# A graph network's node chain without its last table, with the identity folded into a residual and a new order of its round

## The chip, the cores and the metric
One core of a Trainium2 chip runs the whole kernel as one launch. The metric is device time in microseconds from start to end of one execution. Engines: TensorE (PE, matmuls and transposes), VectorE (DVE), ScalarE (ACT), GpSimd (POOL, here mostly issuing gathers), SyncE (SP, issuing loads and stores).

## The reference
Four residual blocks over 50000 nodes of 128 features and 25000 edges sorted by their target `dst`, each followed by a layer norm without weights:

```python
x = LN(x + L0(x))      # max over incoming messages, then relu(z@W1a + agg@W1b + b1) @ W2 + b2
x = LN(x + L1(x))      # three one-head attention layers (GATv2), relu after each, with self loops
x = LN(x + L2(x))      # mean over incoming edges: concat(agg, x) @ weight.T + bias
x = LN(x + L3(x))      # three 4-head attention layers (GAT); relu after the first two, mean of heads in the third
```

With self loops a node without incoming edges attends to itself alone, so its attention layers are plain products: for such nodes L1 is relu(relu(relu(x@S0 + b)@S1 + b)@S2 + b), L2 is x@Wx + l2, and L3 is relu(relu(x@V1 + b1)@V2 + b2)@V3m + b3, V3m being the mean of the heads' matrices.

## The kernel before, in words
The stages follow each other, with all engines waiting for each other in between (`end_phase`).

1. **setup**: weights and flags.
2. **dense** (lines 93 to 116 and 804 to 963): every node is computed as if it had no incoming edge, in chunks of 512 nodes (CH), five lanes at a time (DL), 100 chunks (NCH, rounded up to a multiple of 5; 98 would hold the 50000 nodes). Beside it POOL builds the maps from nodes to edge slots and fetches the rows of x at the edges' ends (`map_pool`, L793).
3. **first, gat2_0, gat2_1, gat2_2, mean, gat4_0, gat4_1, heads**: the same layers over the edges' slots, 49 chunks of 512 slots (ECH, in groups of 7). They gather the source's row from a table. Table k holds NP node rows, written by dense, and then EP slot rows, written by the edge stage before. The last stage, heads, scatters the corrected rows over `out`.

A lane of dense is a chain of named steps, each on one engine. Each lane has one PSUM bank and one buffer for each name. `t0` transposes z, `f0` evicts it, `m0` multiplies with W1a (L863), `f1` is relu, `r0` a product with W2 by rows, `y0` adds z (L930), `st0 var0 sd0 rs0 out0` normalise (L940, L945, L903, L948, L955) into x1. `t1 f0b r1 xs0` gives table 1, `t2 f1b r2 xs1` table 2, `t3 f0c r3 xs2` table 3; `ya` and `y1` finish L1's residual, and `out1` writes x4, which is table 4. `t4 f1c r4` multiplies x4 with Wx, `y2` adds x4, `out2` writes x5. `t5 f0d r5 p5` gives table 5, `t6 f1d r6 p6` table 6. `t7` and `f0e` (relu with bias vb2) are turned back by `t8` and evicted by `x7` as table 7, `r7` multiplies `f0` with V3m, `y3` adds x5 and `out3` writes the output xo. The steps f, xs, p and x7 are ScalarE's L900 (copy) or L898 (relu with bias).

SP's steps (L835 to L850): one per table stores that lane's buffer once its step is done, `xo` stores `out3`, `z` loads the lane's next x, and `stored` waits until all stores of the lane so far have landed and then raises a semaphore. `xs0` on ScalarE and `out1` on VectorE wait for it, since from there on the lane's buffers are written over.

The order on each engine is fixed ahead. `dense_schedule` lays lane l's chain l/5 of a round later, takes the times modulo the round and sorts them; steps past the round's end belong to the chunk before (late). `dense_rounds` runs that list once without the late steps, 19 times in a loop (`Fori`), and the late steps once more. Each engine works its list off in order and waits at each step for the step it depends on. The order of the edge stages comes from ORDER in the same manner: a period for each chunk and an offset for each step.

Steps of the edge stages that the change touches: in gat4_1 `ct` transposes the gathered and own rows into a bank (L368), `cs` scans them (L1496), `rl` applies relu (L1693), `ps` puts the state (L1501), `rw` transposes back (L363), `re` evicts (L1696) and `st` stores to the next table. In heads `pr` transposes the gathered rows, `ea` subtracts the state (L1822) into buffer A, `sc` computes scores and `rt` transposes A back.

Of the kernel before, what the change touches and what calls it, by code (L numbers as in the profile page):

```python
# [5 lines left out]
I32 = mybir.dt.int32  # L6
# [10 lines left out]
NCH = -(-N // (CH * DL)) * DL  # L17
# [5 lines left out]
DIT = NCH // DL  # L23
# [57 lines left out]
class Pass:  # L81
# [20 lines left out]
    "vector:st3:15 vector:var3:10 scalar:sd3:6 vector:rs3:8 vector:out3:17 sync:xo:0").split()]  # L102
DENSE_ROUND = 589


def dense_schedule(engine):
    steps = []
    for lane in range(DL):
        time = lane * DENSE_ROUND // DL
# [10 lines left out]
def turns_of(period, chain_end, score_steps, chain_steps, combine_steps):  # L120
# [10 lines left out]
    for q, (lo, hi) in enumerate(GROUPS):  # L131
# [38 lines left out]
        "ga:pool:-40 sp:dve:-36 pr:pe:52 ea:act:78 sc:pe:88 ot:pe:-11 oe:act:60 os:sp:73",  # L170
        "ev:act:140 m1:dve:135 mrow:pe:145 m2:dve:153 mcol:pe:168 m3:dve:176 ex:act:215 s1:dve:192 srow:pe:214 "
        "s2:dve:216 scol:pe:242 s3:dve:244 fin:pe:276 fo:act:296",
        "ld:sp:-87 mh:pool:-47 mg:dve:-43 ct:pe:-2 cs:dve:-8 rl:act:26 rw:pe:39 ps:dve:105 re:act:77 st:sp:59"),
# [6 lines left out]
        "ga:pool:-205 sp:dve:-33 pr:pe:32 ea:dve:80 sc:pe:119 rt:pe:148 ra:act:208",  # L180
# [9 lines left out]
def build(nc, a, out, dbg):  # L190
    ctx = ExitStack()
    with ctx:
# [10 lines left out]
        node_row = dram("node_row", [NP, 2], I32)  # L203
        table = [None] + [dram(f"table{i}", [TAB, P]) for i in range(1, 8)]
# [3 lines left out]
        names = "z f0 f1 y x1 xs0 xs1 xs2 x4 p5 p6 x7 xo".split()  # L208
# [24 lines left out]
        grow = sb("grow", [P, NT, 2], I32)  # L233
        first_row = sb("first_row", [P, NT], I32)
# [7 lines left out]
        for i, nm in enumerate("Ws0 W1a W1b W2 Wz Wx gb2_rows ww".split()):  # L242
            mats[nm] = seg[:, i * P:(i + 1) * P]
# [47 lines left out]
        for text, layers, per in (  # L291
# [7 lines left out]
                ("ra rb", ["heads"], ECH), ("hs ha hv hw4", ["heads"], HEADS * ECH)):  # L299
# [100 lines left out]
        node_iota = work[:, 10600:10600 + 2 * NP // P].bitcast(I32).rearrange("p (j o) -> p j o", o=2)  # L400
# [96 lines left out]
        def setup_vector(dve):  # L497
# [174 lines left out]
            link(v.tensor_copy(mats["Wx"][:, :], turned[:, P:2 * P]))  # L672
# [85 lines left out]
        def setup_pool(pool):  # L758
# [7 lines left out]
            g.iota(node_iota, pattern=[[1, NP // P], [0, 2]], base=0, channel_multiplier=NP // P).then_inc(s_iota, 1)  # L766
# [42 lines left out]
        def dense_rounds(eng, engine, step):  # L809

            schedule = dense_schedule(engine)
            assert all(late <= 1 for _, late, _, _ in schedule)
            for _, late, lane, name in schedule:
                if not late:
                    step(name, 0, lane)
            with eng.Fori(0, DIT - 1) as i:
                for _, late, lane, name in schedule:
                    step(name, i if late else i + 1, lane)
            for _, late, lane, name in schedule:
                if late:  # L820
                    step(name, DIT - 1, lane)

        def dense_sync(sp):
            rows_of = {"xs0": ("xs0", table[1]), "xs1": ("xs1", table[2]), "xs2": ("xs2", table[3]), "x4": ("out1", table[4]),
                       "p5": ("p5", table[5]), "p6": ("p6", table[6]), "x7": ("x7", table[7]), "xo": ("out3", out)}

            def step(name, it, l):
                if name == "stored":
                    sp.wait_ge(s_zo[l], it * (16 * 8) + 16)
                    sp.sem_inc(D["stored"].sems[l], 1)  # L830
                elif name == "z":
                    D["y0"].wait(sp, it, l)
# [14 lines left out]
            for l in range(DL):  # L847
                sp.wait_ge(s_zo[l], DIT * 16 * 8 + 16)
                sp.wait_ge(s_z[l], (DIT + 1) * 16)

        def dense_tensor(pe):

            turns = {"t0": ("z", None), "t1": ("x1", "out0"), "t2": ("xs0", "xs0"), "t3": ("xs1", "xs1"), "t4": ("x4", "out1"),
                     "t5": ("x5", "out2"), "t6": ("p5", "p5"), "t7": ("p6", "p6"), "t8": ("f0", "f0e")}
# [29 lines left out]
        def dense_scalar(act):  # L884
# [31 lines left out]
        def dense_vector(dve):  # L916
# [3 lines left out]
            def step(name, it, l):  # L920
                y = d["y"][l]
                if name in ("y0", "y2", "y3"):
                    ready, res = {"y0": ("r0", "z"), "y2": ("r4", "x4"), "y3": ("r7", "x5")}[name]
# [4 lines left out]
                    else:  # L928
                        D["out1" if name == "y2" else "out2"].wait(dve, it, l)
# [7 lines left out]
                elif name.startswith("st"):  # L937
                    D["y" + name[2:]].wait(dve, it, l)
                    for j in range(TILES):
                        ins = v.bn_stats(st[:, l, j, :], y[:, j * P:(j + 1) * P])  # L940
# [8 lines left out]
                else:  # L949
                    n = int(name[3:])  # L950
                    D[f"rs{n}"].wait(dve, it, l)
                    if n == 1:
                        D["stored"].wait(dve, it, l)
                    for j in range(TILES):
                        ins = v.tensor_scalar(d[normed[n]][l][:, j * P:(j + 1) * P], y[:, j * P:(j + 1) * P],  # L955
# [72 lines left out]
        def store_rows(sp, layer, i):  # L1028
            sp.wait_ge(S["re"].sem, S["re"].done(layer, i))
            settle(sp, s_sync)  # L1030
            sp.dma_start(slot_rows(table[TARGET[layer]], chunk_at(layer, i), NP), rows(buf(layer, "O" if "O" in BUFS[layer] else "H", i)))\
# [7 lines left out]
        def gather_rows(pool, layer, i, into):  # L1039
            number, col = SOURCE[layer]  # L1040
            for j in range(TILES):
                t = chunk_at(layer, i) * TILES + j
                pool.indirect_dma_start(rows(into)[:, j, :], None, table[number],  # L1043
                                        bass.IndirectOffsetOnAxis(ap=grow[:, t, col:col + 1], axis=0))\
# [130 lines left out]
        def first_vector(dve, layer):  # L1175
            v = nc.vector

# [461 lines left out]
        def gat4_tensor(pe, layer):  # L1639
            k = GAT4.index(layer)  # L1640

            def step(name, i):
# [61 lines left out]
        def gat4_vector(dve, layer):  # L1704
# [3 lines left out]
            def step(name, i):  # L1708
# [9 lines left out]
                elif name == "cs":  # L1718
                    dve.wait_ge(S["rl"].sem, S["rl"].done(layer, i - 2))
                    combine_scan(dve, layer, i)  # L1720
# [29 lines left out]
        def heads_tensor(pe, layer):  # L1750
            def step(name, i):
# [188 lines left out]
```

## Time and profile before

| | us |
|---|---|
| median of 3 runs | 4891.25 (4890.15 to 4905.48) |
| profiled execution, its own time | 4891.62 |
| its span, first to last instruction | 4889.8 |
| PE, DVE, ACT, POOL busy | 4104.1, 3565.6, 2816.0, 2708.0 |
| mean granted TensorE clock | 0.926 of full |

Busy shares are means over stages with different limits. The stages run one after another, so a stage's length counts in full, and within it the engine or the ring of waits that sets its pace. Loads and stores are counted at SP's issue; the DMA share is that of the 16 DMA engines.

### The profile page before, as it was taken

The page shows a single profiled execution, that of the slowest core. Times are in us where ns is not written, and L with a number is a line of the kernel's source. Part 1 is how long each engine was busy: PE and PEld are TensorE (multiplying, and loading weights), DVE is VectorE, ACT ScalarE, POOL GpSimd, SP SyncE. Part 2 cuts the span into 40 slices and gives each one's busy share as a digit, 9 for nine tenths or more (in the row PEclk, how much of TensorE's full clock was granted, in tenths as well). Part 3 has the DMA queues.
Part 4 walks back from the last instruction along what each step waited for, and adds up shares of the span by engine and source line. Part 5 has one row for each costly group of instructions (what it writes and reads, how often), then busy time and mean ns, then how long its engine had stood idle before and what let it go on. Part 6 is the DMA issues. An engine that isn't in the chain of part 4 may idle for free. (4 is left out here: it accounts for less than half of the span.)

```text
span 4889.8 us, 93505 instructions
## 1 busy us (share of the span) xinstructions
PE 4104.1 (84%) x29228; PEld 3488.7 (71%) x29228; DVE 3565.6 (73%) x10831; ACT 2816.0 (58%) x6796; POOL 2708.0 (55%) x2558
## 2 busy tenths in 40 slices
PE   2699999999999889899789779858788778869997
PEld 1588888888888556577567656647677767769996
DVE  6688888888888444477568569957657647759997
ACT  0466666666666455467647659967633313237776
POOL 0577777777200000276377366537688568647774
PEclk7899999999999899999899899969999879879999
DMA  2455567777544233355424335533345424322221
GB/s 67 162 165 171 171 212 251 258 250 251 200 171 157 87 98 91 89 135 152 117 78 123 103 93 140 143 85 100 91 132 146 128 73 119 109 62 72 69 72 51
DMA packets 688409, 640.71 MB, mean 131 GB/s; under 512 B 78183, under 2 KB 533306, under 8 KB 686977
## 3 DMA queue, kind: packets, MB, share of 16 engines
q1 hardware_dynamic: 604816, 483.69, 31.2%
q0 software_dynamic: 83184, 152.34, 11.9%
q8 instruction: 163, 2.67, 0.2%
q14 instruction: 246, 2.01, 0.1%
HBM read 274.06 MB, written 364.47 MB: 131 GB/s over the span
## 5 line engine op out<-in xcount | busy, mean ns | idle before, releaser
L1043 POOL DMA_INDIRECT work<-table,grow x1372 | 1548.4, 1129 | 1571.9 <-SPq L353 1055.6
L363 PE MATMUL bank<-ident,work 128*128 128x128 f32 x7128 | 1010.5, 281 | 314.0 <-ACT work L1576 54.0
L363 PEld LDWEIGHTS bank<-ident,work 128*128 128x128 f32 x7128 | 825.3, 145 | 405.3 <-issue 111.3
L900 ACT ACTIVATE work<-bank 128x512 f32<-128x512 f32 x1000 | 571.0, 595 | 280.1 <-PE bank L363 162.8
L374 PEld LDWEIGHTS bank<-gS,work 128*128 128x128 f32 x3576 | 466.4, 201 | 136.6 <-ACT work L898 52.2
L374 PE MATMUL bank<-gS,work 128*128 128x128 f32 x3576 | 512.7, 289 | 55.0 <-ACT work L898 30.1
L368 PEld LDWEIGHTS bank<-ident,work 128*128 128x128 f32 x2548 | 326.9, 154 | 237.6 <-issue 214.3
L1496 DVE TENSOR_TENSOR_SCAN work<-same,work,bank 128x512 f32<-128x512 uint8 x258 | 328.9, 1275 | 207.0 <-PE bank L368 166.2
L368 PE MATMUL bank<-ident,work 128*128 128x128 f32 x2548 | 380.3, 296 | 100.9 <-issue 91.4
L793 POOL DMA_INDIRECT work<-in_x,work x392 | 385.4, 983 | 123.6 <-issue 109.7
L955 DVE TENSOR_SCALAR work<-work,mv,rs 128x128 f32<-128x128 f32 x1600 | 452.5, 357 | 1.8
L1054 DVE TENSOR_TENSOR_SCAN work<-same,work 128x512 f32<-128x512 uint8 x343 | 435.8, 1270 | 5.0 <-SPq L353 4.1
L374 PE MATMUL bank<-V,work 128*128 128x128 f32 x2384 | 347.2, 290 | 37.4 <-ACT work L1693 17.0
L940 DVE BATCH_NORM_STATS2 st<-work 128x6 f32<-128x128 f32 x1600 | 339.8, 273 | 16.3 <-issue 14.7
L374 PEld LDWEIGHTS bank<-V,work 128*128 128x128 f32 x2384 | 299.2, 197 | 72.3 <-ACT work L900 30.9
L1517 DVE SCALAR_TENSOR_TENSOR work<-work 128x512 f32<-128x512 f32 x294 | 198.6, 675 | 201.0 <-ACT work L1454 194.3
L930 DVE TENSOR_TENSOR work<-bank,work 128x512 f32<-128x512 f32 x300 | 203.9, 680 | 190.5 <-PE bank L384 122.5
L776 POOL DMA_INDIRECT node_row<-work x196 | 194.2, 991 | 210.5 <-DVEq L353 146.2
L1083 ACT ACTIVATE work<-work,neg_mean,rs 128x128 f32<-128x128 f32 x588 | 241.4, 482 | 63.2 <-DVE neg_mean L1073 63.1
L384 PEld LDWEIGHTS bank<-seg,work 128*128 128x128 f32 x1992 | 270.5, 197 | 9.5
L384 PE MATMUL bank<-seg,work 128*128 128x128 f32 x1992 | 271.6, 281 | 0.0
L1743 POOL DMA_INDIRECT out<-work,first_row x196 | 198.9, 1015 | 98.6 <-issue 53.6
(324 smaller groups left out, 8496.5 us busy)
## 6 DMA issues: line engine op xcount, KB each, us to landing
table<-work SPq DMA_DIRECT2D x1043, 256.0 KB, 2.6
work<-table SPq DMA_DIRECT2D x245, 256.0 KB
work<-own SPq DMA_DIRECT2D x147, 256.0 KB, 2.8
work<-in_x SPq DMA_DIRECT2D x105, 256.0 KB
out<-work SPq DMA_DIRECT2D x100, 256.0 KB
own<-work SPq DMA_DIRECT2D x98, 256.0 KB
work<-table,grow POOLq DMA_INDIRECT x1372, 2.9
work<-in_dst_all SPq DMA_DIRECT2D x8, 1568.5 KB, 7.1
```

The source lines that it names most:

```text
L363: ins = nc.tensor.transpose(dst[:, j * P:(j + 1) * P], src[:, j * P:(j + 1) * P], ident[:, :])
L368: ins = nc.tensor.matmul(dst[:, j * P:(j + 1) * P], src[:, j * P:(j + 1) * P], ident[:, :], start=first and j == 0, stop=last and j == TIL ...
L374: ins = nc.tensor.matmul(dst[:, j * P:(j + 1) * P], src[:, j * P:(j + 1) * P], mat[:, :], start=True, stop=True)
L384: ins = nc.tensor.matmul(dst[:, j * P:(j + 1) * P], src[:, j * P:(j + 1) * P], mat[:, :], start=False, stop=stop and j == TILES - 1)
L793: pool.indirect_dma_start(rows(xring[n])[:, j, :], None, a["x"], bass.IndirectOffsetOnAxis(ap=cols[:, t:t + 1], axis=0)).then_inc(s_xg[n], 16)
L900: ins = nc.scalar.activation(d[buf][l], bank[l][:, :], ACT.Copy)
L940: ins = v.bn_stats(st[:, l, j, :], y[:, j * P:(j + 1) * P])
L955: ins = v.tensor_scalar(d[normed[n]][l][:, j * P:(j + 1) * P], y[:, j * P:(j + 1) * P], mv[:, l, j, 0:1], rs[:, l, j:j + 1], ALU.subtract, ...
L1043: pool.indirect_dma_start(rows(into)[:, j, :], None, table[number], bass.IndirectOffsetOnAxis(ap=grow[:, t, col:col + 1], axis=0))\
L1054: nc.vector.tensor_tensor_scan(piece, same_as_before(layer, i), piece, start, ALU.mult, ALU.add).then_inc(S["sp"].sem, 1)
L1083: ins = nc.scalar.activation(to[:, j * P:(j + 1) * P], src[:, j * P:(j + 1) * P], ACT.Identity, bias=neg_mean[:, n, j:j + 1], scale=rs[:, ...
L1496: v.tensor_tensor_scan(along(layer, into), same_as_before(layer, i), along(layer, bank[4 + i % 2][:, :]), start, ALU.mult, ALU.add).then_i ...
```

## The change
It drops `t8` and `x7` and with them table 7 of the nodes: `r7` uses `f0e` at once. Table 6 gets a second slot part: gat4_1 stores its rows there, now without relu (its `rw` turns buffer V in place of R and waits for `cs`). heads gathers from table 6 with its own indices `grow7`, and a new ScalarE step `er` applies relu with bias vb2 between `pr` and `ea`. `r4` uses Wxi = Wx + identity, so `y2` goes, and `st2` and `out2` read the bank. NCH is 98, so the last round has three lanes. The dense order is given by offsets for each step in place of durations; the turns of gat4_0 are new, the others stay.

```diff
-NCH = -(-N // (CH * DL)) * DL
+NCH = -(-N // CH)
-DIT = NCH // DL
+DIT = -(-NCH // DL)
...
-    "tensor:t0:8 scalar:f0:9 tensor:m0:12 scalar:f1:9 tensor:r0:15 vector:y0:13 "
-    "vector:st0:15 vector:var0:10 scalar:sd0:6 vector:rs0:8 vector:out0:17 sync:z:0 "
...
-DENSE_ROUND = 589
+    "tensor:t0:0 scalar:f0:20 tensor:m0:50 scalar:f1:33 tensor:r0:86 vector:y0:136 vector:st0:141 vector:var0:155 "
+    "scalar:sd0:94 vector:rs0:186 vector:out0:191 sync:z:117 tensor:t1:153 scalar:f0b:140 tensor:r1:169 sync:stored:106 "
+    "scalar:xs0:174 tensor:t2:201 scalar:f1b:184 tensor:r2:218 scalar:xs1:196 sync:xs0:168 tensor:t3:226 scalar:f0c:197 "
+    "tensor:r3:256 scalar:xs2:224 sync:xs1:421 vector:ya:306 vector:y1:307 sync:xs2:126 vector:st1:334 vector:var1:362 "
+    "scalar:sd1:304 vector:rs1:379 vector:out1:393 sync:x4:469 tensor:t4:358 scalar:f1c:335 tensor:r4:373 vector:st2:422 "
+    "vector:var2:425 scalar:sd2:380 vector:rs2:447 vector:out2:461 tensor:t5:443 scalar:f0d:421 tensor:r5:456 scalar:p5:440 "
+    "tensor:t6:481 scalar:f1d:476 tensor:r6:503 scalar:p6:484 sync:p5:629 tensor:t7:517 scalar:f0e:520 sync:p6:596 "
+    "tensor:r7:541 vector:y3:597 vector:st3:619 vector:var3:640 scalar:sd3:570 vector:rs3:648 vector:out3:670 sync:xo:656").split()]
+DENSE_ROUND = 561
...
-        for eng, name, takes in DENSE_STEPS:
+        for eng, name, offset in DENSE_STEPS:
             if eng == engine:
+                time = lane * DENSE_ROUND // DL + int(offset)
                 steps.append((time % DENSE_ROUND, time // DENSE_ROUND, lane, name))
-            time += int(takes)
...
-            with eng.Fori(0, DIT - 1) as i:
+            with eng.Fori(0, DIT - 2) as i:
                 for _, late, lane, name in schedule:
                     step(name, i if late else i + 1, lane)
             for _, late, lane, name in schedule:
-                if late:
+                if late or there(DIT - 1, lane):
+                    step(name, DIT - 2 if late else DIT - 1, lane)
+            for _, late, lane, name in schedule:
+                if late and there(DIT - 1, lane):
                     step(name, DIT - 1, lane)
...
-                    sp.wait_ge(s_zo[l], it * (16 * 8) + 16)
+                    sp.wait_ge(s_zo[l], it * (16 * 7) + 16)
                     sp.sem_inc(D["stored"].sems[l], 1)
...
-                        "r3": ("f0", "f0c", "gS2", None), "r4": ("f1", "f1c", "Wx", "l2"), "r5": ("f0", "f0d", "V1", None),
-                        "r6": ("f1", "f1d", "V2", None), "r7": ("f0", "x7", "V3m", "b3")}
+                        "r3": ("f0", "f0c", "gS2", None), "r4": ("f1", "f1c", "Wxi", "l2"), "r5": ("f0", "f0d", "V1", None),
+                        "r6": ("f1", "f1d", "V2", None), "r7": ("f0", "f0e", "V3m", "b3")}
...
-                    D["y" + name[2:]].wait(dve, it, l)
+                    D["r4" if name == "st2" else "y" + name[2:]].wait(dve, it, l)
+                    of = bank[l][:, :] if name == "st2" else y
...
+                        pe.wait_ge(S["cs"].sem, S["cs"].done(layer, i))
+                        ins = transpose4(buf(layer, "V", i), bank[6 + i % 2])
...
+                elif name == "er":
+                    act.wait_ge(S["pr"].sem, S["pr"].done(layer, i))
+                    act.wait_ge(S["sc"].sem, S["sc"].done(layer, i - 2))
+                    act.wait_ge(S["rt"].sem, S["rt"].done(layer, i - 2))
+                    nc.scalar.activation(buf(layer, "A", i), bank[0][:, :], ACT.Relu, bias=c["vb2"][:, :]).then_inc(S["er"].sem, 1)
...
-                    v.tensor_tensor(buf(layer, "A", i), bank[0][:, :], part(layer, i), ALU.subtract).then_inc(S["ea"].sem, 1)
+                    b = buf(layer, "A", i)
+                    v.tensor_tensor(b, b, part(layer, i), ALU.subtract).then_inc(S["ea"].sem, 1)
```

## Rows read from the trace of the kernel before

**Rows 1.** Stretches of the span: busy us (x instructions) per engine, clock, DMA share, GB/s.

```profile
core 0: us, PE busy (x) PEld busy (x) DVE busy (x) ACT busy (x) POOL busy (x), PEclk, DMA share, GB/s
150.90:1613.50 1462.60, 1355.25 (x10500) 1229.24 (x10500) 1218.24 (x5700) 947.22 (x1901) 847.74 (x882) 0.97 0.60 198
```

**Rows 2.** Line 863, 600 to 900 us: duration ns, first and last start; two records a chunk.

```profile
L863 PEld LDWEIGHTS bank<-work,seg x42: 192/192/193, 609.9 to 893.7; 128*128 128x128 f32 x42
```

**Rows 3.** Timeline, 700 to 716 us: start, us, engine, line, instruction.

```profile
705.65 1.16 PE L374 MATMUL bank<-V,work 128*128 128x128 f32 x8
...
708.40 0.60 PE L363 MATMUL bank<-ident,work 128*128 128x128 f32 x4
...
708.83 0.38 PE L380 MATMUL bank<-bias_b,ones 96*128 96x512 bf16 x1
...
709.05 1.05 PE L384 MATMUL bank<-seg,work 128*128 128x128 f32 x8
...
709.94 0.60 PE L363 MATMUL bank<-ident,work 128*128 128x128 f32 x4
```

**Rows 4.** Stretches of one turn of the loop each.

```profile
700.00:771.00 71.00, 66.73 (x531) 60.75 (x529) 61.33 (x288) 47.64 (x96) 56.36 (x60) 1.00 0.80 259
1300.00:1371.00 71.00, 67.86 (x541) 61.88 (x539) 62.28 (x294) 48.00 (x97) 0.00 (x0) 1.00 0.49 174
```

**Rows 5.** Groups of instructions, 300 to 1500 us: busy us, mean ns, idle before.

```profile
L900 ACT ACTIVATE work<-bank 128x512 f32<-128x512 f32 x848 | 484.1, 595 | 215.7 <-PE bank L363 126.2 <-PE bank L374 80.7 <-issue 0.9
...
L940 DVE BATCH_NORM_STATS2 st<-work 128x6 f32<-128x128 f32 x1356 | 288.0, 273 | 15.0 <-issue 13.9
...
L930 DVE TENSOR_TENSOR work<-bank,work 128x512 f32<-128x512 f32 x255 | 173.3, 679 | 133.3 <-PE bank L384 69.7 <-issue 58.2
...
L898 ACT ACTIVATE work<-bank,c_gb 128x512 f32<-128x512 f32 x170 | 115.7, 680 | 41.2 <-PE bank L363 41.2
...
L933 DVE TENSOR_TENSOR work<-work,seg 128x512 f32<-128x512 f32 x84 | 57.3, 682 | 0.0
```

**Rows 6.** Line 793, whole span: duration ns, first and last start.

```profile
L793 POOL DMA_INDIRECT work<-in_x,work x392: 938/947/1670, 666.1 to 1253.6; - x196
```

**Rows 7.** Waits of VectorE, 300 to 1500 us: total us, times, longest.

```profile
DVE work L930 <- issue: 58.2, 17, 4.6
DVE st L940 <- issue: 13.9, 17, 1.6
```

**Rows 8.** Waits of SP, 300 to 1500 us; these two are all.

```profile
SPq L359 <- ACT work L900: 383.1, 203, 3.7
SPq L359 <- DVE work L955: 358.8, 166, 7.1
```

**Rows 9.** Groups of VectorE in the stage mean: statistics read from PSUM.

```profile
L1060 DVE BATCH_NORM_STATS2 st<-bank 128x6 f32<-128x128 f32 x196 | 43.6, 285 | 26.0 <-PE bank L384 26.0
```

**Rows 10.** Timeline of SP's issues near 704 and 711 us.

```profile
704.19 1.00 SPq L842 DMA_DIRECT2D table<-work  x2
...
711.08 0.33 SPq L842 DMA_DIRECT2D out<-work  x1
711.64 0.33 SPq L842 DMA_DIRECT2D table<-work  x1
```

**Rows 11.** The last store of dense, and the waits for landed stores (L848).

```profile
1613.21 0.33 SPq L842 DMA_DIRECT2D out<-work  x1
...
L848 SPq EVENT_SEMAPHORE  x2: 28/28/28, 1613.6 to 1615.3; - x2
```

**Rows 12.** Timeline of gat4_1's tail.

```profile
4283.34 1.28 DVE L1496 TENSOR_TENSOR_SCAN work<-same,work,bank 128x512 f32<-128x512 uint8 x1 [2.29 <-PE bank L368]
...
4284.66 0.72 ACT L1693 ACTIVATE work<-work,c_vb 128x512 f32<-128x512 f32 x1 [2.52 <-DVE work L1496]
...
4285.43 1.11 PE L363 MATMUL bank<-ident,work 128*128 128x128 f32 x4 [2.23 <-ACT work L1693]
...
4288.39 1.28 DVE L1496 TENSOR_TENSOR_SCAN work<-same,work,bank 128x512 f32<-128x512 uint8 x1 [2.29 <-PE bank L368]
```

**Rows 13.** A stretch of heads; columns as in rows 1.

```profile
4400.00:4860.00 460.00, 426.05 (x3621) 412.70 (x3620) 431.51 (x940) 346.32 (x1058) 327.77 (x326) 0.99 0.23 68
```

More of the change, by code:

```diff
@@ L22 @@
 NP, EP = NCH * CH, ECH * CH
-DIT = NCH // DL
+NRP = -(-NP // P)
+DIT = -(-NCH // DL)
 NT = EP // P
@@ L201, in dram @@
             return nc.dram_tensor(name, shape, dt, kind=kind).ap()
-        node_row = dram("node_row", [NP, 2], I32)
-        table = [None] + [dram(f"table{i}", [TAB, P]) for i in range(1, 8)]
+        node_row = dram("node_row", [NRP * P, 2], I32)
+        table = [None] + [dram(f"table{i}", [TAB, P]) for i in range(1, 6)] + [dram("table6", [TAB + EP, P])]
+        table.append(table[6])
         own = {0: dram("own0", [EP, P]), 1: dram("own1", [EP, P]), 5: dram("own5", [EP, P])}
         staged = dram("staged", [EP, P])
-        names = "z f0 f1 y x1 xs0 xs1 xs2 x4 p5 p6 x7 xo".split()
+        names = "z f0 f1 y x1 xs0 xs1 xs2 x4 p5 p6 xo".split()
         DENSE = len(names) * DL * CH
@@ L233, in build @@
         grow = sb("grow", [P, NT, 2], I32)
+        grow7 = sb("grow7", [P, NT], I32)
         first_row = sb("first_row", [P, NT], I32)
@@ L241, in build @@
         X, U, F_, B_, M_, W_, C_, WS, S_ = [seg[:, i * GW:(i + 1) * GW] for i in range(9)]
-        for i, nm in enumerate("Ws0 W1a W1b W2 Wz Wx gb2_rows ww".split()):
+        for i, nm in enumerate("Ws0 W1a W1b W2 Wz gb2_rows ww".split()):
             mats[nm] = seg[:, i * P:(i + 1) * P]
@@ L812, in dense_rounds, with there @@
             assert all(late <= 1 for _, late, _, _ in schedule)
+            def there(it, lane):
+                return it * DL + lane < NCH
             for _, late, lane, name in schedule:
@@ L824, in dense_sync @@
             rows_of = {"xs0": ("xs0", table[1]), "xs1": ("xs1", table[2]), "xs2": ("xs2", table[3]), "x4": ("out1", table[4]),
-                       "p5": ("p5", table[5]), "p6": ("p6", table[6]), "x7": ("x7", table[7]), "xo": ("out3", out)}
+                       "p5": ("p5", table[5]), "p6": ("p6", table[6]), "xo": ("out3", out)}
             def step(name, it, l):
                 if name == "stored":
-                    sp.wait_ge(s_zo[l], it * (16 * 8) + 16)
+                    sp.wait_ge(s_zo[l], it * (16 * 7) + 16)
                     sp.sem_inc(D["stored"].sems[l], 1)
                 elif name == "z":
+                    if isinstance(it, int) and it == DIT - 1:
+                        return
                     D["y0"].wait(sp, it, l)
@@ L921, in step @@
                 y = d["y"][l]
-                if name in ("y0", "y2", "y3"):
-                    ready, res = {"y0": ("r0", "z"), "y2": ("r4", "x4"), "y3": ("r7", "x5")}[name]
+                if name in ("y0", "y3"):
+                    ready, res = {"y0": ("r0", "z"), "y3": ("r7", "x5")}[name]
                     D[ready].wait(dve, it, l)
@@ L928, in step @@
                     else:
-                        D["out1" if name == "y2" else "out2"].wait(dve, it, l)
+                        D["out2"].wait(dve, it, l)
                     ins = v.tensor_tensor(y, bank[l][:, :], d[res][l], ALU.add)
@@ L1030, in store_rows @@
             settle(sp, s_sync)
-            sp.dma_start(slot_rows(table[TARGET[layer]], chunk_at(layer, i), NP), rows(buf(layer, "O" if "O" in BUFS[layer] else "H", i)))\
+            sp.dma_start(slot_rows(table[TARGET[layer]], chunk_at(layer, i), TAB if layer == "gat4_1" else NP), rows(buf(layer, "O" if "O" in BUFS[layer] else "H", i)))\
               .then_inc(stored.sem(layer, i), 16)
@@ L1042, in gather_rows @@
                 t = chunk_at(layer, i) * TILES + j
-                pool.indirect_dma_start(rows(into)[:, j, :], None, table[number],
-                                        bass.IndirectOffsetOnAxis(ap=grow[:, t, col:col + 1], axis=0))\
+                where = grow7[:, t:t + 1] if layer == "heads" else grow[:, t, col:col + 1]
+                pool.indirect_dma_start(rows(into)[:, j, :], None, table[number][0:TAB + EP if layer == "heads" else TAB, :],
+                                        bass.IndirectOffsetOnAxis(ap=where, axis=0))\
                     .then_inc(gathered.sem(layer, i), 16)
@@ L1176, in first_vector @@
             v = nc.vector
+            link(dve, v.tensor_scalar(grow7[:, :], grow[:, :, 0], float(NP), float(EP), ALU.is_ge, ALU.mult))
+            link(dve, v.tensor_tensor(grow7[:, :], grow7[:, :], grow[:, :, 0], ALU.add))
             def step(name, i):
@@ L1719, in step @@
                     dve.wait_ge(S["rl"].sem, S["rl"].done(layer, i - 2))
+                    if layer == "gat4_1":
+                        dve.wait_ge(S["rw"].sem, S["rw"].done(layer, i - 2))
                     combine_scan(dve, layer, i)
@@ L1756, in step @@
                     pe.wait_ge(gathered.sem(layer, i), gathered.landed(layer, i))
-                    pe.wait_ge(S["ea"].sem, S["ea"].done(layer, i - 1))
+                    pe.wait_ge(S["er"].sem, S["er"].done(layer, i - 1))
                     ins = transpose4(buf(layer, "G", i), bank[0])
```

42 lines of the change are left out of this document (20 added, 22 removed), and 8 rows, old and new, of tables (DENSE_STEPS, moves).

## The prediction
> **What bounds the kernel now.** I read the stretch of the node chain ("dense") first [rows 1]. It runs from 150.9 to 1613.5 us, 1462.6 us or 30% of the span. TensorE is busy 93% of it, VectorE 83%, ScalarE 65%. POOL builds the edge maps beside it and has issued its last fetch of x at 1253.6 us [rows 6], before the chain ends, so the chain's own pace sets the end of the stage. That pace is read from `m0`, which each chunk has once: 21 chunks start from 609.9 to 893.7 us, 20 intervals of 14.19 us [rows 2]. A turn of the loop (5 lanes) is 71 us, 20 turns are 1419 us, and 43 us are fill and drain.
>
> TensorE's floor comes from starts that follow each other without a gap [rows 3]: a group of four transposes takes 0.43 us (708.40 to 708.83), a bias product 0.22, a group of four products 0.89 (709.05 to 709.94), and `m0` moves as many columns as such a group. A chunk has 9, 3, 8 and 1 of them: 3.9 + 0.7 + 7.1 + 0.9 = 12.6 us. VectorE is busy 61 to 62 us of a 71 us turn, 12.3 a chunk [rows 4], and stands still where its loop jumps back, once a turn: (58.2 + 13.9)/17 = 4.2 us [rows 7]. So neither is full: 4.8 us of VectorE's turn are waits that the order makes. SP waits for engines only; no landing DMA is among its waits [rows 8].
>
> **The change part by part.** Dropping `t8` and `x7` takes 0.43 us from TensorE, 0.60 from ScalarE and one store of 256 KB from each chunk; TensorE's floor is 12.2 us. Dropping `y2` takes 0.68 from VectorE [rows 5]. Against it `st2` and `out2` now read PSUM. Statistics from PSUM took 285 ns and from SBUF 273 [rows 5, 9]: 4 x 12 ns = 0.05 us. The normalising subtraction from PSUM has no row. An add with one PSUM operand took 679 ns and one without 682 [rows 5], so I take 0; the other end is 0.3 us a chunk, half of such an add. VectorE goes to 11.7 us a chunk. Two chunks of 100 go, 28 us at the old pace. All of this is gain only if the engines set the pace.
>
> The Trainium skill, "VectorE: DVE Perf Modes", section "The perf-mode tier table (the rule you actually need)", gives a float32 tensor_scalar twice the speed from SBUF (1227 ns for 2048 elements, against 2293 at the single rate, which it says PSUM operands get). No row here shows it. By it `out2` would lose about 0.27 us a chunk, an estimate from that page: 26 us in 98 chunks where VectorE sets the pace.
>
> **The new order** moves SP's list too. Sorting the new offsets gives for SP, around lane 0: `xs2` of lane 4, `x4` of 1, `p6` of 0, `xs0` of 4, `p5` of 0, `xs1` of 2, `xo` of 0, `stored` of 0, `z` of 0, and then the same one lane on. `stored` waits until all seven stores of its lane have landed, and the last of them, `xo`, is now issued directly ahead of it; before, eight items lay between the two. ScalarE's `xs0` waits for `stored`. That closes a ring: `xs2` of lane 4 done, SP works off six more stores, `xo` lands, `stored`, `xs0` of lane 0, then t2, f1b, r2, xs1, t3, f0c, r3 and `xs2` of lane 0. No engine can run ahead of it; a lane step is at least its sum:
> - SP wakes 0.1 us after ScalarE. The six items behind have long been ready (`out3` of lane 0 stands 15 VectorE steps ahead of the `ya` that needs this `xs2`). Consecutive issues start 0.67 and 0.56 us apart [rows 10]: 6 x 0.60 = 3.6 us.
> - `xo` lands. The stage's last store was issued at 1613.21 and SP's wait for it was over at 1615.3 [rows 11]: 2.1 us.
> - `stored` and ScalarE's wake 0.1, `xs0` itself 0.60.
> - From the end of `xs0`: t2 0.60, f1b 0.68, r2 1.16, xs1 0.60, t3 0.60, f0c 0.68, r3 1.16, xs2 0.60 [rows 3, 5] are 6.1, and eight hops of 0.05 (4284.66 + 0.72 to 4285.43 [rows 12]) make 6.5. TensorE's list has r7 of lane 2 ahead of r2, and r5 and t4 ahead of r3, which wait for ScalarE in their turn: 0.4 and 0.2 more, 7.1 us.
>
> Sum: 0.1 + 3.6 + 2.1 + 0.1 + 0.6 + 7.1 = 13.6 us. VectorE fits inside, but for the one step in five with its jump back. From `xs2` through its list up to `out1` (16 of 20 steps, 9.4 us), t4, r3 and `xs2` it is 9.4 + 0.1 + 0.5 + 1.2 + 0.6 = 11.8 us, and with the 4.2 us 16.0. A turn is 4 x 13.6 + 16.0 = 70.4 us, 14.1 a chunk, nearly as before.
>
> From 666 to 1254 us POOL fetches and stores rows of x [rows 6]. There the DMA share is 0.80 at 259 GB/s, against 0.49 at 174 GB/s without it [rows 4]. 174/0.49 is 355 GB/s, 0.74 us for a store; with 0.3 of the engines taken it is 1.05 us. Seven stores issued 0.6 us apart then queue up by 6 x 0.45 = 2.7 us. The old order spreads them, so no row shows this: the landing is between 2.1 and 4.8 us, and I take the middle, 3.5. The step is 15.0 us, a turn 4 x 15.0 + 16.0 = 76, 15.2 a chunk.
>
> Dense stage: 590 us at 15.2 hold 38.8 chunks, the other 59.2 at 14.1 take 835, fill and drain 43: 1468 us, +5. The work saved is not on the ring.
>
> The Trainium skill, "DMA: Bandwidth & Descriptors", section "Anatomy of one DMA — SWDGE (gpsimd) path", gives 2.0 us and bytes/436e9 for a DMA. That is 2.6 us for such a store, 0.5 above the row; by the page the stage would be some 45 us longer.
>
> **The other stages.** In gat4_1 `rw` waits for `cs` in place of `rl`. At its tail a chunk goes round cs, rl, rw, ct, cs in 5.05 us (4283.34 to 4288.39), and rw starts 0.77 us after rl [rows 12]. Seven chunks give -5 us, stalls behind rl elsewhere some more: -7 (0 to -15). gat4_0 gets new turns for the same work, which no row prices: 0, from -12 to +12. In heads ScalarE gets `er`, 49 x 0.68 = 33 us. It is busy 346 of 460 us there, VectorE 432, TensorE 426 [rows 13], so it has room, but pr, er, ea, sc is 0.7 us longer: +5 (0 to +33). The rows stored to the second part of `table6`, the two steps for `grow7` and the dropped copy of `Wx` are under 1 us together.
>
> Sum: 5 - 7 + 5 = +3. The profiled execution took 4891.6 us, 1.8 of them around its span of 4889.8, and the median of the runs is 4891.25, so it stands for them. Forecast 4895 us.
>
> **Rivals.** (A) The ring is looser than summed (stores issued quicker, or landing while others are issued) and engines set the pace. Then the old turn of 71 us loses what VectorE loses, 5 x 0.63 = 3.1 us: 67.9, 13.6 a chunk, 98 x 13.6 + 43 = 1376, -87, 4803 us; if half of the 4.8 us of waits go too, 13.1 a chunk, 4754. For it: every engine has less to do. Against it: the ring holds whatever the engines do. (B) The slower side: a step's stores queue behind each other and POOL's. With the upper landing of 4.8 us the step is 16.3 for 590 us, and with 0.5 us more elsewhere 14.6. 36.2 and 61.8 chunks: 590 + 902 + 43 = 1535, +72, 4962 us. It decides from a mean step of 1419/98 = 14.5 us. (C) ScalarE becomes the late one in heads and gat4_0's turns do harm: +33 + 12 - 7 + 5, 4935 us. That the steps named do go is plain from the code.
>
> **How the numbers follow.** A measurement of this kernel can tell about 0.3%, 15 us. Forecast 0.42, its own range 4840 to 4940: 0.12 of it faster, 0.18 no change, 0.12 slower. A 0.30, faster. B 0.18 and C 0.10, slower. Faster 0.42, within 0.3% 0.18, slower 0.40. The range leaves out the lower part of A and the upper part of B: 4775 to 4970.
>
> **What would show it.** The m0 interval: by the forecast 14.1 us after 1254 and about 15 from 666 to 1254, by A 13.6 in both. SP: 98 waits of 2 us and more for landed stores, and ScalarE's L900 (`xs0`) waiting for SP. VectorE's idle time grows though it has less to do. gat4_1's tail goes from 5.05 to 4.3 us a chunk. In heads no engine waits for ScalarE more than before. The prediction is wrong if SP has no wait for stores: then the ring never bound, and A holds.

## The result, and the profile after

| us | before | changed | forecast (stages: difference) |
|---|---|---|---|
| median | 4896.35 (4890.15 to 4905.48, 4 runs) | 5045.97 (5037.03 to 5065.32, 4 runs) | 4895 |
| ratio | | 1.031 (1.027 to 1.035) | 1.00 |
| span of the profiled execution | 4889.8 | 5051.3 | |
| dense | 1464.6 | 1642.5 | +5 |
| gat4_0, gat4_1, heads | 402.3, 387.1, 559.9 | 402.7, 379.2, 564.0 | 0, -7, +5 |

Each stage ends with a wait of all engines; a stage's length here runs from VectorE's arrival at one such wait to its arrival at the next. The loss is 3.1%, and dense alone makes +178 of the span's +161.5. The stage "first" shows 14 us less, but it was left as it was, and over the kernels below that leave it alone it reads anything from 402 to 423: scatter.

Line numbers move: L900 is now L912 (ScalarE's plain evictions, `xs0` among them), L842 is L853 (stores), L863 is L875 (`m0`), `stored` is L839, the fetch of z L848. L362 (before: L359) is the helper line in which SP waits for a step. The whole stage and the two turns of [rows 1] and [rows 4], in the changed kernel:

```profile
core 0: us, PE busy (x) PEld busy (x) DVE busy (x) ACT busy (x) POOL busy (x), PEclk, DMA share, GB/s
145.80:1792.00 1646.20, 1358.23 (x9898) 1251.79 (x9898) 1174.33 (x5491) 888.94 (x1766) 840.20 (x882) 0.91 0.48 157
700.00:771.00 71.00, 57.13 (x400) 53.25 (x399) 46.99 (x223) 35.79 (x72) 56.33 (x60) 0.88 0.65 207
1300.00:1371.00 71.00, 61.80 (x474) 56.87 (x473) 56.17 (x267) 41.52 (x84) 0.00 (x0) 0.95 0.40 144
```

In the turn near 700 TensorE went from 67 to 57 us of work, VectorE from 61 to 47, ScalarE from 48 to 36. No engine is near full, and the DMA engines are less busy too. Something makes them all wait. The waits from 300 to 1500 us name it, where VectorE's and SP's lists of [rows 7, 8] held nothing of the kind (total us, times, longest):

```profile
ACT work L912 <- SPq L839: 271.1, 69, 5.5
PEld bank L366 <- ACT work L912: 222.1, 71, 4.7
PE bank L366 <- ACT work L912: 208.7, 71, 4.5
DVE work L942 <- PE bank L387: 197.8, 69, 5.4
```

ScalarE waits for `stored`, 69 times and 3.9 us each; TensorE waits for that ScalarE step, VectorE for TensorE. SP's own waits over the whole span, where [rows 8] had engines only:

```profile
SPq L362 <- ACT work L912: 811.2, 99, 14.0
SPq L839 <- DMA out<-work: 284.4, 93, 4.7
```

93 waits for the landing of `out`, one a chunk, and 99 for `xs2`: in dense SP waits for hardly anything but one of the two. This is the ring of the prediction. The rate at which it turns is the distance of `m0` (two records a chunk; first and last start), here in three stretches of the changed kernel:

```profile
L875 PEld LDWEIGHTS bank<-work,seg x50: 190/191/192, 256.1 to 662.5; 128*128 128x128 f32 x50
L875 PEld LDWEIGHTS bank<-work,seg x66: 190/191/192, 679.4 to 1254.7; 128*128 128x128 f32 x66
L875 PEld LDWEIGHTS bank<-work,seg x66: 190/191/192, 1254.6 to 1731.4; 128*128 128x128 f32 x66
```

The 9th chunk starts at 256.1 (before: 255.9), so the fill is untouched. Then 25 chunks at (679.4 - 256.1)/25 = 16.9 us, 32 at (1254.7 - 679.4)/32 = 18.0, and 32 at (1731.4 - 1254.6)/32 = 14.9. The forecast had 14.1, 15.2, 14.1. Before, the same two rows at the ends of the stage were

```profile
L863 PEld LDWEIGHTS bank<-work,seg x60: 191/192/193, 255.9 to 665.9; 128*128 128x128 f32 x60
L863 PEld LDWEIGHTS bank<-work,seg x44: 192/192/192, 1251.9 to 1542.7; 128*128 128x128 f32 x44
```

which is (1542.7 - 255.9)/91 = 14.14 us a chunk. The loss is 89 x (16.58 - 14.14) = 217 us, less 28 for two chunks and some 11 of a shorter drain.

SP's timeline shows each turn of the ring: six stores from the one that `xs2` sets free, then `xo`, then the fetch of z, which follows the end of the wait at `stored` by 0.4 us, once a turn (where SP's loop jumps back) by 0.9, 0.5 on the mean. First a step beside POOL's fetches, then two after them (start, us, instruction):

```profile
716.06 3.54 SPq L853 DMA_DIRECT2D table<-work  x6
```

```profile
1359.30 3.09 SPq L853 DMA_DIRECT2D table<-work  x6
1362.57 0.51 SPq L853 DMA_DIRECT2D out<-work  x1
1365.82 0.35 SPq L848 DMA_DIRECT2D work<-in_x  x1
1373.49 3.08 SPq L853 DMA_DIRECT2D table<-work  x6
1376.74 0.51 SPq L853 DMA_DIRECT2D out<-work  x1
1379.98 0.35 SPq L848 DMA_DIRECT2D work<-in_x  x1
```

From 1359.30: 3.27 us until `xo` is issued, 3.25 until z is, 7.67 until the next `xs2` has set SP free, 14.19 in all; in this stretch three steps of five are like that and two take 15.4 to 16.7. Beside POOL, from 716.06, `xo` follows at 719.76 and z at 724.71, the next `xs2` store at 733.30: 3.70, 4.95 and 8.59. Means of all the whole steps of a stretch, cut in the same three parts (the forecast's terms cut alike: landing and 0.5 to the fetch; the rest with a fifth of the step that holds VectorE's jump back):

| us | issues | landing + 0.5 | chain | step |
|---|---|---|---|---|
| forecast, alone | 3.6 | 2.6 | 7.9 | 14.1 |
| 1300 to 1600, 19 steps | 3.45 | 3.52 | 8.10 | 15.1 |
| forecast, beside x fetches | 3.6 | 4.0 | 7.6 | 15.2 |
| 700 to 1200, 27 steps | 4.00 | 4.71 | 9.28 | 18.0 |
| 250 to 500, 13 steps | 3.64 | 4.56 | 9.03 | 17.2 |

The chain is longer where the waits are. This is the step ahead of the one at 716, from `stored` on, in the changed kernel's timeline (idle time and its releaser in brackets):

```profile
705.39 0.60 ACT L912 ACTIVATE work<-bank 128x512 f32<-128x512 f32 x1 [5.19 <-SPq L839]
...
706.04 1.12 PE L366 MATMUL bank<-ident,work 128*128 128x128 f32 x4 [4.20 <-ACT work L912]
...
707.38 1.92 PE L387 MATMUL bank<-V3m,work 128*128 128x128 f32 x8
...
709.08 1.92 PE L377 MATMUL bank<-gS,work 128*128 128x128 f32 x8
...
712.80 1.06 PE L377 MATMUL bank<-V,work 128*128 128x128 f32 x8
```

After 4.2 us without work TensorE's transposes take 1.12 in place of 0.60 us and its products 1.92 in place of 1.06, nearly the ratio of the two levels, 2.4 and 1.2 GHz; from 712.80 on they are back. The granted clock of that turn is 0.88 where [rows 4] had 1.00. The slow products sit on the ring.

### The profile page after: what moved, and what is told of

It reads as the page before. It is cut to its first block and busy times, and to the rows that moved or that the text cites. A ratio compares the mean times of both kernels' runs of the same rounds, so it can differ in the third digit from the quotient of the medians.

```text
span 5051.3 us, 91264 instructions
## 1 busy us (share of the span) xinstructions
PE 4092.4 (81%) x28626; PEld 3498.5 (69%) x28626; DVE 3526.8 (70%) x10620; ACT 2783.1 (55%) x6709; POOL 2707.7 (54%) x2558
## 5 line engine op out<-in xcount | busy, mean ns | idle before, releaser
L366 PEld LDWEIGHTS bank<-ident,work 128*128 128x128 f32 x6664 | 791.3, 148 | 626.6 <-ACT work L912 279.9
L912 ACT ACTIVATE work<-bank 128x512 f32<-128x512 f32 x882 | 507.7, 595 | 637.8 <-SPq L839 339.2
L377 PE MATMUL bank<-gS,work 128*128 128x128 f32 x3528 | 531.4, 300 | 28.3 <-ACT work L1490 23.4
L377 PEld LDWEIGHTS bank<-gS,work 128*128 128x128 f32 x3528 | 489.6, 215 | 43.1 <-ACT work L1490 32.6
L371 PEld LDWEIGHTS bank<-ident,work 128*128 128x128 f32 x2548 | 323.5, 152 | 239.6 <-issue 212.5
L795 POOL DMA_INDIRECT work<-in_x,work x392 | 379.2, 967 | 123.1 <-issue 116.7
L377 PE MATMUL bank<-V,work 128*128 128x128 f32 x2352 | 328.1, 284 | 21.5 <-ACT work L1713 17.7
L969 DVE TENSOR_SCALAR work<-work,mv,rs 128x128 f32<-128x128 f32 x1176 | 325.5, 351 | 3.7
L942 DVE TENSOR_TENSOR work<-bank,work 128x512 f32<-128x512 f32 x196 | 134.6, 687 | 262.6 <-PE bank L387 262.6
L778 POOL DMA_INDIRECT node_row<-work x196 | 194.2, 991 | 209.4 <-DVEq L356 144.5
L1829 ACT ACTIVATE work<-work,alc 128x128 f32<-128x128 f32 x784 | 243.5, 390 | 16.4 <-PE bank L366 15.2
L953 DVE BATCH_NORM_STATS2 st<-work 128x6 f32<-128x128 f32 x1176 | 252.1, 278 | 0.2
L1362 PE MATMUL bank<-work,attp 128*32 128x128 f32 x1176 | 228.3, 276 | 12.8 <-DVE work L1534 9.7
```

Of the source, the lines that this page charges most:

```text
L366: ins = nc.tensor.transpose(dst[:, j * P:(j + 1) * P], src[:, j * P:(j + 1) * P], ident[:, :])
L371: ins = nc.tensor.matmul(dst[:, j * P:(j + 1) * P], src[:, j * P:(j + 1) * P], ident[:, :], start=first and j == 0, stop=last and j == TIL ...
L377: ins = nc.tensor.matmul(dst[:, j * P:(j + 1) * P], src[:, j * P:(j + 1) * P], mat[:, :], start=True, stop=True)
L795: pool.indirect_dma_start(rows(xring[n])[:, j, :], None, a["x"], bass.IndirectOffsetOnAxis(ap=cols[:, t:t + 1], axis=0)).then_inc(s_xg[n], 16)
L912: ins = nc.scalar.activation(d[buf][l], bank[l][:, :], ACT.Copy)
L953: ins = v.bn_stats(st[:, l, j, :], of[:, j * P:(j + 1) * P])
```

## The experiments

Theory: SP's list closes a ring through the landing of `xo`, which sets the pace. Rivals: the new order of the compute engines is itself worse; or POOL's traffic is the cause and the list only shows it. Each ratio is against the kernel before, run beside it.

**Open the ring, and leave the compute order alone.** Only SP's offsets are changed: `stored` 114 units behind `xo`, the stores spread.

```diff
-sync:z:117 sync:stored:106 sync:xs0:168 sync:xs1:421 sync:xs2:126 sync:x4:469 sync:p5:629 sync:p6:596 sync:xo:656
+sync:z:110 sync:stored:195 sync:xs0:215 sync:xs1:237 sync:xs2:265 sync:x4:365 sync:p5:480 sync:p6:525 sync:xo:642
```

> The changed kernel with new offsets for SP's steps alone: each store at the time its data is made, xo of a lane right after out3, stored of that lane a whole lane step later (SP list: eight items between xo and stored, as before the change). Compute lists are untouched. Ring theory (xs2, six issues, landing of xo, stored, xs0, the chain to xs2): the ring is gone and engines set the pace, 13.6 us a lane step in place of 15 to 17.7, dense about 1376 us in place of 1640, the kernel about 4780 us (4740 to 4840); SP has no wait for a landed store. Rival (the new order of TensorE, ScalarE and VectorE, or their reads of PSUM, are what is slow): it stays above 5000 us, and VectorE and TensorE keep their long waits.

4764.86 us, ratio 0.973 (0.969 to 0.976). Dense is 1339.4 us. SP has no wait for a landing left from 700 to 1200 us:

```profile
SPq L362 <- ACT work L912: 269.4, 179, 3.3
SPq L362 <- DVE work L942: 42.0, 37, 4.2
SPq L362 <- DVE work L969: 12.3, 23, 1.3
```

Nine numbers of SP's list are worth 303 us of dense. POOL's traffic is the same, so it isn't the cause by itself.

**Close the ring in the kernel before.** Its compute order and all its steps, with SP's items at the changed kernel's places (`x7` put ahead of `xo`).

```diff
+SYNC_AT = {"z": 117, "stored": 106, "xs0": 168, "xs1": 421, "xs2": 126,
+           "x4": 469, "p5": 629, "p6": 596, "x7": 602, "xo": 656}
...
+            for name, offset in SYNC_AT.items():
+                time = lane * 561 // DL + offset
```

> The kernel before with its SP list alone laid as in the changed kernel (xo of a lane directly ahead of stored of that lane, both behind the wait for xs2 of the lane before; x7 right after p6). Ring theory: the ring is the same with one more store in it (0.6 us), so the lane step goes from 14.2 to some 15.5 to 18 us and the kernel to 5050 to 5200 us. Rival (compute order): within 1% of the kernel before, 4890 us.

5301.12 us, ratio 1.083 (1.079 to 1.086), dense 1870.8. SP's waits from 700 to 1200 us:

```profile
SPq L368 <- ACT work L909: 240.9, 25, 10.6
SPq L839 <- DMA out<-work: 89.8, 24, 4.8
```

The same two waits, 24 steps in 500 us: 4.8 of issues, 5.0 of landing, 10.3 of chain, 20 us a step. The list alone does the harm. Its size is above the 5050 to 5200 expected: one store more is on this ring, and the chain takes 10.3 us where `xs0` to `xs2` stand elsewhere among ScalarE's steps. Why this chain is so long was not tried.

**The removals with the old order.** The changed kernel with the durations of before less `t8`, `x7` and `y2`, a round of 558.

```diff
-    "tensor:t0:0 scalar:f0:20 tensor:m0:50 scalar:f1:33 tensor:r0:86 vector:y0:136 vector:st0:141 vector:var0:155 "
+    "tensor:t0:8 scalar:f0:9 tensor:m0:12 scalar:f1:9 tensor:r0:15 vector:y0:13 "
...
-DENSE_ROUND = 561
+DENSE_ROUND = 558
```

> The changed kernel with all its removals (t8, x7, y2, table 7, two chunks) but with the old chain of durations for the order of dense, less the three steps, round 558. Ring theory: stored is far from xo again, nothing binds but engines; old turn less what VectorE loses, 13.6 us a lane step, about 4790 us (4750 to 4850), close to e1. Rival (PSUM reads or the removals themselves cost): near 4890 us or above.

4765.65 us, ratio 0.974 (0.971 to 0.976), dense 1341.5: the same as with the new compute order and spread stores. At that spread the new compute order is worth nothing and costs nothing, so the rival that blames it is out.

**Move `xo` ahead in SP's list.**

```diff
-"... sync:xo:656"
+"... sync:xo:571"
```

> The changed kernel with one number changed: SP's xo from 656 to 571, which puts the store of xo of a lane just ahead of the wait for xs2 of the lane before, so that it is issued and lands while SP waits there; stored stays where it is, behind xs2 and five issues. Ring theory: the ring loses the landing (2.1 us, 3 to 4.5 in the loop) and one issue: its sum is 11 us, below the engines' pace, so about as fast as e1 (4740 to 4850 us). If the six issues and the wait for xs2 were what holds ScalarE, and not the landing, it stays above 4950 us.

4898.19 us, ratio 1.001 (0.999 to 1.003), dense 1457.2: missed. SP's waits from 700 to 1200 us:

```profile
SPq L362 <- ACT work L912: 238.1, 33, 10.3
SPq L839 <- DMA table<-work: 88.6, 33, 4.3
```

`stored` waits for all stores of its lane, and `p5` of that lane stands two items ahead of it. The ring now closes through `p5`, four issues behind `xs2` in place of six. I had looked at `xo` alone. The step fell from 18.0 to 15.3 us.

**Keep TensorE at work in the wait.** Twelve products of the identity with itself, into a bank that dense doesn't use, ahead of `t2`'s wait for `xs0`.

```diff
+if name == "t2":
+    for _ in range(12):
+        nc.tensor.matmul(bank[7][:, 0:P], ident[:, :], ident[:, :], start=True, stop=True)
```

> The changed kernel with 12 more products of two identities ahead of t2's wait for xs0, in each lane step, into a bank that dense doesn't use (2.6 us of TensorE at full clock, result unused). They fill the wait in which TensorE stood still for 2 to 4 us and after which its granted clock was low and a product group took 1.92 us. Clock theory: the ring's chain from xs0 to xs2 goes back from 10.4 us to about 7.7 in the stretch with POOL's fetches; 35 to 40 lane steps get 2 us shorter and the rest some 0.5: dense 1640 to about 1550 us, kernel about 4950. Rival (the slow chain is only the queue of work that had waited, the clock costs nothing): the same 5040 us or, with the filling in the way, up to 5150.

5004.41 us, ratio 1.023 (1.020 to 1.027), against 1.031. Right in direction, half in size. From 700 to 1200 us:

```profile
core 0: us, PE busy (x) PEld busy (x) DVE busy (x) ACT busy (x) POOL busy (x), PEclk, DMA share, GB/s
700.00:1200.00 500.00, 467.27 (x3798) 435.52 (x3797) 362.74 (x1700) 275.39 (x551) 392.34 (x419) 0.99 0.66 214
```

The clock is 0.99, against 0.88 without the added products. Issues 3.95, landing 4.93, chain 7.64: a step of 16.5 in place of 18.0, and the chain is back at the forecast's 7.6. A product with `V3m` takes 280 ns on the mean in place of 393. Dense is 1577.0, 65 us less. So the clock is worth 1.5 us a step here and in the map phase (17.2 to 15.7). From 1300 us on, where waits are shorter, it is worth nothing: 15.1 both times.

**Take POOL's traffic away.** Its loop over x's rows (`fetch_pool` here) moved behind dense; run once, for the pace alone.

```diff
 end_phase(pool)
+fetch_pool(pool)
+end_phase(pool)
```

> The changed kernel with POOL's fetch of the rows of x moved behind the dense stage (one more meeting of all engines), so that the chain's stores have the DMA engines to themselves. The kernel as a whole gets longer by the fetch, some 590 us less what dense gains. Contention theory: the interval of m0 between 700 and 1250 us is 15 us as it was after 1300 us, in place of 17.7, and SP's waits for landed stores are 3 us and not 4.5; dense 1640 to about 1530 us. Rival (the interval of 17.7 has another cause than POOL's transfers): 17.7 stays.

5551.82 us, since 995 us of fetches and of "first" now follow dense. The pace is what was asked for. The changed kernel, and this one:

```profile
700.00:1200.00 500.00, 398.88 (x2792) 371.87 (x2791) 329.60 (x1549) 249.71 (x498) 391.33 (x418) 0.88 0.63 204
```

```profile
700.00:1200.00 500.00, 435.76 (x3354) 400.72 (x3353) 396.62 (x1866) 299.97 (x598) 0.00 (x0) 0.96 0.39 141
```

Issues 3.43, landing 3.54, chain 8.00, a step of 15.0, nearly as in the late stretch of the changed kernel (15.1). POOL's x traffic lengthens all three parts, by 0.6, 1.2 and 1.3. From 250 to 500 us nothing changed (17.4 a step, landing and 0.5 are 4.61): there POOL still scatters and fetches the maps, and I had not counted that phase as traffic.

**A list tuned by hand.** From the first experiment, `stored` earlier.

```diff
-sync:z:110 sync:stored:195
+sync:z:118 sync:stored:160
```

> e1 with SP's stored moved from 195 to 160 and z from 110 to 118. In e1 ScalarE still waited 1.0 us a lane step for SP before xs0, as stored stood behind other stores. Theory: that wait was on the path of some steps; without it dense 1339 to 1280 to 1330 us, kernel 4700 to 4765. Rival: it was slack, the same 4765 us within 0.3%. If stored is now so early that the landing binds again, it is slower than e1.

4726.79 us, ratio 0.967 (0.964 to 0.971), dense 1303.9, 13.0 us a chunk from 700 to 1200:

```profile
L875 PEld LDWEIGHTS bank<-work,seg x76: 190/191/192, 711.9 to 1193.3; 128*128 128x128 f32 x76
...
700.00:1200.00 500.00, 478.94 (x3891) 446.53 (x3890) 455.40 (x2160) 349.80 (x692) 391.69 (x422) 1.00 0.77 250
```

TensorE is at work 96% of the time and VectorE 91%. In ScalarE's waits `stored` no longer occurs, where the first experiment still had 38 of 1.0 us. This is 37 us of dense below the old order, and there ScalarE waited for `stored` only 3 times, 1.5 us in all, so with a fitting SP list the new compute order does bring something.

**Put `y2` back** (and `Wx`, and statistics and normalisation from SBUF) into that kernel.

```diff
-"r4": ("f1", "f1c", "Wxi", "l2")
+"r4": ("f1", "f1c", "Wx", "l2")
...
-vector:st2:422
+vector:y2:421 vector:st2:422
```

> e7 with one part of the change undone: r4 with Wx, the sum y2 on VectorE back, statistics and normalisation of that layer read from SBUF and not from PSUM. VectorE gets 0.68 us a chunk more and 0.3 less (the PSUM read of out2: four took 1.37 us against 1.09): +0.4 x 98 = 39 us if VectorE sets the pace, and one more hop in the lane's chain. Expected 20 to 60 us above e7. If only TensorE sets the pace: the same as e7.

4786.94 us, ratio 0.979 (0.976 to 0.982): 60 us slower, 50 of them in dense, where 39 had been computed from VectorE's work alone. The folded identity brings at least what was computed once VectorE and TensorE set the pace.

**A short burst, with `stored` still directly behind `xo`**, but both early in the round.

```diff
-sync:stored:106 sync:p5:629 sync:p6:596 sync:xo:656
+sync:stored:18 sync:p5:566 sync:p6:564 sync:xo:577
```

> The changed kernel with four of SP's offsets changed (p6 564, p5 566, xo 577, stored 18): p5 and p6 go ahead of the wait for xs2, and xo and stored directly behind xs2, so x4, xs0 and xs1 come after stored. The ring stays closed (xs2, one store, xo, its landing, stored, xs0), but five of its six issues ahead of xo are gone, and nearly nothing is queued ahead of xo. Ring theory: the step loses 5 x 0.6 us of issues and about 1 us of landing: 15.0 to about 11 in the stretch without POOL's transfers and 18 to 13 with them, so engines set the pace nearly everywhere: dense 1300 to 1380 us, kernel 4720 to 4810. If the landing alone was what counted, as its longest single term, the step falls by 1 us only and the kernel stays above 4900.

4712.59 us, ratio 0.967 (0.963 to 0.972), dense 1305.6; the kernel is a little below the 4720 to 4810 expected. SP's waits from 700 to 1200 us, and ScalarE's for `stored`:

```profile
SPq L362 <- ACT work L912: 192.2, 39, 10.0
SPq L839 <- DMA out<-work: 106.2, 38, 3.5
...
ACT work L912 <- SPq L839: 5.5, 14, 0.7
```

SP still waits 2.8 us for every landing, yet ScalarE waits for `stored` only 14 times, 0.4 us each. The wait alone costs nothing here: dense is as long as with the tuned list. What cost was its place on a ring with six issues ahead of it and `xs0` close behind it.

This kernel also shows `xo` with one store issued shortly ahead of it in place of six. Beside the x fetches, and with POOL silent:

```profile
909.02 0.33 SPq L853 DMA_DIRECT2D out<-work  x1
912.39 1.93 SPq L853 DMA_DIRECT2D table<-work  x4
...
1366.80 0.33 SPq L853 DMA_DIRECT2D out<-work  x1
1369.25 1.93 SPq L853 DMA_DIRECT2D table<-work  x4
```

The store that follows is issued 0.2 us after the wait for `xo` is over. From the issue of `xo` to the end of that wait the mean is 3.2 us from 700 to 1200 us (39 steps, the changed kernel: 4.2) and 2.4 us from 1300 us on (10 steps, the changed kernel: 3.0).

**Two chunks fewer, alone**, in the kernel before.

```diff
-NCH = -(-N // (CH * DL)) * DL
+NCH = -(-N // CH)
...
```

> The kernel before with one part of the change: 98 chunks in place of 100, the last round with three lanes, the loop one turn shorter. Theory: two chunks of 14.19 us at the old pace, -28 us, 4860 us (4850 to 4875). Rival: the empty chunks lay in the drain, where lanes run one by one, and cost less: -10 us or nothing.

4852.08 us against 4880.14: -28, ratio 0.9945 (0.9925 to 0.9964).

**`rw` of gat4_1 waits for `rl` again**, in the tuned kernel.

```diff
+pe.wait_ge(S["rl"].sem, S["rl"].done(layer, i))
 pe.wait_ge(S["cs"].sem, S["cs"].done(layer, i))
```

> e7 with the wait of gat4_1's rw for rl put back beside that for cs (the transpose still reads V). Theory: gat4_1 gets the 8 us back that it lost by the change, 5 of them in its tail, where the round goes from about 4.3 to 5.05 us a chunk: kernel +8 us over e7 (4727), all of it in gat4_1. Rival: the 8 us come from elsewhere (other phase of the engines' order), gat4_1 unchanged.

4734.05 us, ratio 0.970 (0.965 to 0.975); gat4_1 is 385.9 against 379.4. Over all kernels here it is 377.5 to 380.3 without that wait and 385.1 to 387.1 with it. (The medians of the whole kernels, 4734 and 4727, lie within the scatter of the runs.)

## Why the prediction was wrong, by its own steps

- **The ring** was right in place and members: `xs2`, six issues, `xo`, `stored`, `xs0`. What was said to show it did: 93 waits for landed stores, ScalarE's wait for SP, VectorE idle though it has less to do. The first two experiments show that it is the cause.
- **The landing** is the term that failed first. 2.1 us came from the stage's last store [rows 11], which lands with nothing behind it and few stores ahead. On the ring `xo` has six stores of 256 KB issued 0.6 us apart ahead of it, and took 3.5 - 0.5 = 3.0 us with POOL silent, 4.2 beside the x fetches where 3.5 was taken from a range of 2.1 to 4.8, and 4.1 beside the map phase, where 2.1 was taken. The "alone" value applied nowhere. With one store ahead (the short burst) it was 2.4 and 3.2, so the burst ahead goes with 0.6 to 1.0 us of it; that kernel's order differs in other places too, so this price was not tried by itself.
- **The clock** had no term. The chain was summed from durations at full clock [rows 3]. With waits of 4 us TensorE ran part of each chain at 1.2 GHz, +1.5 us a step before 1254 us (the filling experiment).
- **The issues**: 3.6 was right alone (3.45) and 0.4 short beside POOL.
- **The late steps.** The forecast had one step of five at 16.0, where VectorE's loop jumps back; with POOL silent two of five take 15.4 to 16.7. What makes the second one late was not tried.
- Sum, with measured steps in place of the forecast's: 32 x (18.0 - 15.2) + 25 x (16.9 - 14.1) + 32 x (14.9 - 14.1) = 90 + 70 + 26 = 186 us. The forecast's 1468 had 38.8 chunks beside the x fetches; with 32 it is 1468 - 6.8 x 1.1 = 1460, and with the 186 it is 1646, against 1642.5.
- **Rival B** named this side and its mechanism, from a mean step of 14.5 us; the mean was 16.6. Its 4962 was too low by the map phase and the clock, which it lacked as well. Its upper end bounded one term of three.
- **Rival A** (engines set the pace, 13.6 to 13.1 a chunk) is what the work saved is worth without the ring: 13.3 with the spread list, 13.0 with the tuned one, where 4803 to 4754 was computed and 4765 and 4727 measured. "The work saved is not on the ring" fits: the engines idle more though they have less to do, and between the changed kernel and the one with the short burst, which differ in four of SP's places, lie 1642.5 - 1305.6 = 337 us of dense.
- **`out2` from PSUM** was taken at 0. The groups of VectorE from 300 to 1500 us:

```profile
L969 DVE TENSOR_SCALAR work<-work,mv,rs 128x128 f32<-128x128 f32 x852 | 235.9, 353 | 2.6
...
L969 DVE TENSOR_SCALAR work<-bank,mv,rs 128x128 f32<-128x128 f32 x283 | 96.7, 404 | 52.8 <-issue 50.7
```

  96.7/283 = 0.342 us of busy time against 235.9/852 = 0.277, so 0.26 us for the four of a chunk. The estimate from the Trainium skill, "VectorE: DVE Perf Modes", section "The perf-mode tier table (the rule you actually need)", was 0.27, and the trace agrees with it; the add from PSUM that I went by [rows 5] was the wrong neighbour. It didn't change this result. The other estimate, a landing of 2.6 us by 2.0 us and bytes/436e9 (the Trainium skill, "DMA: Bandwidth & Descriptors", section "Anatomy of one DMA — SWDGE (gpsimd) path"), is nearer than my 2.1, but that section is on DMAs issued by GpSimd, and these stores are SP's. The means on the ring, 3.0 to 4.2, are above both; the short burst's 2.4 with POOL silent lies between them.
- **The other stages** came as computed: gat4_1 -7.9 (-7), heads +4.1 (+5), gat4_0 +0.4 (0), two chunks -28 (-28); so rival C did not come. One sign failed: in heads VectorE now waits 29 us for `er`, where it had waited 27 for TensorE, and all waits for ScalarE there go from 68 to 95 us, yet the stage grew by 4. gat4_1's tail goes round in (4457.10 - 4446.02)/3 = 3.7 us where 4.3 was expected:

```profile
4446.02 1.28 DVE L1513 TENSOR_TENSOR_SCAN work<-same,work,bank 128x512 f32<-128x512 uint8 x1 [1.59 <-PE bank L371]
...
4457.10 1.28 DVE L1513 TENSOR_TENSOR_SCAN work<-same,work,bank 128x512 f32<-128x512 uint8 x1 [0.78 <-PE bank L371]
```

## What to carry to other kernels

On an in-order queue, a wait for "all stores landed" closes a ring when a producer's step hangs on it and the queue's earlier items hang on that producer. Its sum is issues, landing and chain, and each term must be taken from a row in the same company: a landing behind as many stores and beside the same traffic, a chain at the clock that such waits leave. Where that sum comes near the engines' pace, leave slack in the list, on both sides of the wait: here 79 units of a round of 561 between a lane's last store and `stored` did best, 114 units made ScalarE wait 1.0 us a step and dense 35 us longer, and `stored` directly behind the store did as well as 79 where it stood well ahead of its reader. Too little slack cost 300 us.

## What was not expected of the hardware

- A wait of 4 us in each ring step of 18 brought the granted clock from 1.00 to 0.88 over the turn, so a stall on a ring makes the rest of the ring longer; 12 small products in the wait took that back (0.99, a step 1.5 us shorter).
- POOL's map phase moves little, yet the landing and 0.5 were as long beside it (4.56) as beside the x fetches (4.71). The DMA queues of the changed kernel from 250 to 500 us (packets, MB, share of 16 engines), and POOL's two loops of that phase:

```profile
q1 hardware_dynamic: 16686, 30.40, 37.2%
q0 software_dynamic: 6018, 0.19, 2.5%
...
L778 POOL DMA_INDIRECT node_row<-work x196: 971/972/1490, 150.0 to 408.0; - x196
...
L783 POOL DMA_INDIRECT grow<-node_row,work x196: 938/944/1461, 412.5 to 661.9; - x196
```

  0.19 MB in 6018 packets, 2.5% of the engines' time. Without the x fetches (the sixth experiment) the later stretch fell to 3.54 and this one stayed at 4.61. The trace parts the two loops: from the issue of `xo` to the end of the wait it is 4.5 us on the mean from 250 to 410 (9 steps), while POOL scatters `node_row` (L778), 3.5 us from 415 to 640 (14 steps), while it fetches from it (L783), and 3.0 with POOL silent; the sixth experiment's kernel shows the same 4.5 and 3.5. So the lateness goes with the scatters above all. That they cause it was not tried.
